# A scaled-row kernel: 16 partitions of the first half tile load through GpSimd's queue, and the last tile's first piece is stored in like parts

### Which function is being tuned?

```python
# B, D = 16384, 2048; all float32
scale = X @ alphas            # alphas [D, 1], so one number for each row
return initial * scale + X + bias
```

### What does the change do?

GpSimd's queue issues four transfers at the start: 8 of 16 parts of the bias, 8 partitions of the first half tile of X, the other 8 parts of the bias, 8 more partitions of X. SyncE loads the other 112 partitions, and ScalarE no longer loads the bias. The first piece of the last tile's store (4 rows of each partition) becomes one transfer of 112 partitions and two of 8, all on SyncE. TensorE waits for both parts of the bias and VectorE, before its loop, for both small loads of X.

```diff
+GROUP = 8
+EVEN = PARTITIONS - 2 * GROUP
...
-            load_x(0, 0)
+            sp.dma_start(x_halves[0:EVEN, 0], tile_of(X, 0)[0:EVEN, half(0)]).then_inc(x_loaded[0], DMA_DONE)
             load_init(0, 0)
             load_x(0, 1)
...
             for first, after in LAST_PIECES:
                 sp.wait_ge(mixes_done, LAST * ROWS + after)
-                sp.dma_start(tile_of(out, LAST)[:, first:after],
-                             init_tiles[:, LAST % SLOTS, first:after]).then_inc(last_stored, DMA_DONE)
+                rows = slice(first, after)
+                source, target = init_tiles[:, LAST % SLOTS, rows], tile_of(out, LAST)[:, rows]
+                if first == 0:
+                    sp.dma_start(target[0:EVEN], source[0:EVEN]).then_inc(last_stored, DMA_DONE)
+                    for p in range(EVEN, PARTITIONS, GROUP):
+                        sp.dma_start(target[p:p + GROUP], source[p:p + GROUP]).then_inc(last_stored, DMA_DONE)
+                else:
+                    sp.dma_start(target, source).then_inc(last_stored, DMA_DONE)
...
-            sp.wait_ge(last_stored, len(LAST_PIECES) * DMA_DONE)
+            sp.wait_ge(last_stored, (len(LAST_PIECES) + 2) * DMA_DONE)
...
         def _(pe):
-            pe.wait_ge(bias_loaded, DMA_DONE)
+            pe.wait_ge(bias_loaded, 2 * DMA_DONE)
...
         def _(dve):
             dve.wait_ge(bias_ready, BANKS)
+            for g in range(2):
+                dve.wait_ge(group_loaded[g], DMA_DONE)
...
         def _(pool):
+            parts = bias.rearrange("(a d) -> a d", a=1).rearrange("p (a d) -> p a d", a=SPRAY)
+            for g in range(2):
+                taken = slice(g * GROUP, (g + 1) * GROUP)
+                pool.dma_start(bias_row[:, taken], parts[:, taken]).then_inc(bias_loaded, DMA_DONE)
+                last = slice(EVEN + g * GROUP, EVEN + (g + 1) * GROUP)
+                pool.dma_start(x_halves[last, 0], tile_of(X, 0)[last, half(0)]).then_inc(group_loaded[g], DMA_DONE)
             pool.wait_ge(bias_ready, BANKS)
...
         def _(act):
             act.dma_start(alphas_row, alphas.rearrange("d a -> a d")).then_inc(alphas_loaded, DMA_DONE)
-            act.dma_start(bias_row, parts_of(bias.rearrange("(a d) -> a d", a=1))).then_inc(bias_loaded, DMA_DONE)
```

More of the change, by code:

```diff
@@ L68, in rec_scale_program @@
         x_loaded = [sem(f"x_loaded{h}") for h in range(HALVES)]
+        group_loaded = [sem(f"group_loaded{g}") for g in range(2)]
         init_loaded = [sem(f"init_loaded{s}") for s in range(SLOTS)]
@@ L208, in _ @@
         def _(act):
-            def parts_of(vector):
-                return vector.rearrange("p (a d) -> p a d", a=SPRAY)
             act.dma_start(alphas_row, alphas.rearrange("d a -> a d")).then_inc(alphas_loaded, DMA_DONE)
-            act.dma_start(bias_row, parts_of(bias.rearrange("(a d) -> a d", a=1))).then_inc(bias_loaded, DMA_DONE)
             for b in range(BANKS):
```

### What did one profiled run look like?

How to read it: one execution, slowest core, us unless ns; L and a number is a source line. 1 busy time by engine, 2 the same in 40 slices (tenths; PEclk the granted TensorE clock), 3 DMA queues, 4 the chain that set the end, 5 groups by cost and what they waited for, 6 DMA issues and landing times.

```text
span 936.7 us, 964 instructions
## 1 busy us (share of the span) xinstructions
PE 14.0 (1%) x16; PEld 5.1 (1%) x16; DVE 792.9 (85%) x449; ACT 3.6 (0%) x5; POOL 287.1 (31%) x68
## 2 busy tenths in 40 slices
PE   5000000000000000000000000000000000000000
PEld 2000000000000000000000000000000000000000
DVE  2989899998897888978889798896988979889793
ACT  1000000000000000000000000000000000000000
POOL 1323333331233312333123332133321333213330
DMA  9999999999999999999999999999999999999998
GB/s 404 448 402 440 438 420 420 435 444 439 425 427 430 448 425 439 423 434 442 434 420 432 435 437 439 442 413 437 449 420 437 442 416 441 445 425 430 427 439 355
DMA packets 9539, 402.68 MB, mean 430 GB/s; under 512 B 1073, under 2 KB 1089, under 8 KB 1089
## 3 DMA queue, kind: packets, MB, share of 16 engines
q1 hardware_dynamic: 9504, 402.66, 99.6%
q10 hardware_dynamic: 34, 0.02, 0.0%
HBM read 268.45 MB, written 134.22 MB: 430 GB/s over the span
## 4 chain that ended last, share of the span: by engine, by line
DVE 46%; DMA 46%; issue 4%; PE 1%; DVEq 1%; SPq 0%; ACT 0%
DMA x_halves<-in_r_X_dram 46%; DVE products L173 18%; DVE init_tiles L191 15%; DVE x_halves L178 13%; PE alphas_all L145 1%; PE products L149 1%; DVE scales L173 1%; DVEq L41 0%; DMA init_tiles<-in_L_rec_alphas_dram 0%; DVEq L160 0%; SPq L94 0%; ACT bias_all L217 0%; DVEq L183 0%; SPq L104 0%; DVEq L185 0%
## 5 line engine op out<-in xcount | busy, mean ns | idle before, releaser
L204 POOL TENSOR_TENSOR x_halves<-x_halves,bias_all 128x2048 f32<-128x2048 f32 x64 | 286.9, 4503 | 621.6 <-DVE scales L173 621.6
L173 DVE CUSTOM_DVE_ANT_0 products<-x_halves,alphas_all 128x2048 f32<-128x2048 f32 x128 | 293.8, 2296 | 82.8 <-DMA x_halves<-in_r_X_dram 63.1
L191 DVE SCALAR_TENSOR_TENSOR init_tiles<-init_tiles,scales,x_halves 128x2048 f32<-128x2048 f32 x128 | 292.4, 2346 | 46.1 <-DMA init_tiles<-in_r_initial_dram 43.8
L178 DVE TENSOR_TENSOR x_halves<-x_halves,bias_all 128x2048 f32<-128x2048 f32 x64 | 203.9, 3225 | 0.0
L173 DVE DVE_READ_ACCUMULATOR2_ANT scales<- 128x1 f32 x128 | 17.9, 140 | 0.0
L145 PE MATMUL alphas_all<-init_tiles,ones 1*128 1x512 f32 x8 | 7.2, 1072 | 2.4 <-DMA init_tiles<-in_L_rec_alphas_dram 2.4
L149 PE MATMUL products<-init_tiles,ones 1*128 1x512 f32 x8 | 7.0, 1056 | 0.0
L149 PEld LDWEIGHTS products<-init_tiles,ones 1*128 1x128 f32 x8 | 2.7, 332 | 4.2 <-issue 3.6
L145 PEld LDWEIGHTS alphas_all<-init_tiles,ones 1*128 1x128 f32 x8 | 2.5, 325 | 5.5 <-issue 5.5
L217 ACT COPY bias_all<-products 128x512 f32<-128x512 f32 x4 | 2.3, 585 | 11.5 <-PE products L149 11.5
L217 ACT ACT_TABLE_LOAD x1 | 1.3, 1283 | 1.9 <-issue 1.9
## 6 DMA issues: line engine op xcount, KB each, us to landing
x_halves<-in_r_X_dram SPq DMA_DIRECT2D x32, 4096.0 KB, 29.5
out_dram<-init_tiles SPq DMA_DIRECT2D x1, 4096.0 KB, 29.4
out_dram<-init_tiles SPq DMA_DIRECT2D x2, 2048.0 KB, 13.5
init_tiles<-in_r_initial_dram SPq DMA_DIRECT2D x16, 29.0
out_dram<-init_tiles SPq DMA_DIRECT2D x15, 51.7
init_tiles<-in_L_rec_alphas_dram ACTq DMA_DIRECT2D x1, 8.0 KB
init_tiles<-in_L_rec_bias_dram ACTq DMA_DIRECT2D x1, 8.0 KB, 7.0
```

Source lines behind the costliest of these rows:

```text
L173: nc.vector.tensor_tensor_reduce(out=products[:], in0=x_halves[:, h, r], in1=alphas_all[:], scale=1.0, scalar=0.0, op0=ALU.mult, op1=ALU.a ...
L178: nc.vector.tensor_tensor(x_halves[:, h, r], x_halves[:, h, r], bias_all[:], ALU.add).then_inc(shifted[h][r], 1)
L191: nc.vector.scalar_tensor_tensor(out=row, in0=row, scalar=scales[:, h, r:r + 1], in1=x_halves[:, h, r], op0=ALU.mult, op1=ALU.add).then_in ...
L204: nc.gpsimd.tensor_tensor(x_halves[:, h, r], x_halves[:, h, r], bias_all[:], ALU.add).then_inc(shifted[h][r], 1)
```

### What were the times without the change?

| | |
|---|---|
| time, median of 3 runs | 937.87 us (937.77 to 937.91) |
| the profiled execution's own time | 938.53 us |
| its span | 936.7 us |
| VectorE busy | 792.9 us, 85% |
| GpSimd busy | 287.1 us, 31% |
| HBM read, written | 268.45 MB, 134.22 MB |
| packets of SyncE's queue | 9504 |
| load of half a tile of X, issue to landing | 29.5 us (median of 32) |
| store of a tile, issue to landing | 51.7 us (median of 15) |

### Did it help?

| | before | after |
|---|---|---|
| time, median | 937.87 us (5 runs, 937.77 to 938.33) | 965.99 us (5 runs, 965.18 to 966.53) |
| the profiled execution's own time, span | 938.53, 936.7 us | 966.53, 964.7 us |
| SyncE's queue: packets, share of the engines' span | 9504, 99.6% | 9504, 98.5% |
| GB/s over the span | 430 | 417 |
| VectorE busy | 792.9 us | 792.9 us |

The account below looks back on a forecast made before the run. The prediction took the DMA stream as the bound: 402.66 MB at 430 GB/s, one queue filling 99.6% of the span. 937.87 + 1.0 (start) + 0.3 (spread) gave about 939; forecast 938.9 us, range 934.0 to 942.0.

Parts of the forecast that it names:

- It moves the same bytes, so its stream still takes 936 us: Whole kernel: the same 402.66 MB at 430 GB/s, so the stream still takes 936 us.
- The bias lands at about 10 us instead of 8.3, VectorE is 1 us late, and that costs 1 us: Start: the bias through GpSimd's queue, partly behind a load of X, lands later and delays VectorE: +1 us.
- The queue runs dry at 67.8 us, and that gap takes the delay nearly whole: At 67 to 69 us: VectorE releases loads and store just as seven half-tile units run out; its delay appears: +1 us.
- Eight engines take both extra parts, and of the 1.2 us I count 0.3: Start: eight engines lag 2.4 us, the others run dry 1.2 us earlier; slow engines set the end, so +0.3 us.
- The strongest way to the other side is that mixed reads and writes go faster: Eight lagging engines read while others write, half a per cent above 430 GB/s: 933.5 us; no separate chance given.
- the full sum: The kernel before plus start delay and uneven spread: 937.87 + 1.0 + 0.3, given as about 939 us.

Follow-up runs that it names:

- 112 + 16: The kernel before, with the last store's first piece as one transfer of 112 partitions and one of 16: 946.23 us against 938.16, ratio 1.0100.

### Why was the prediction wrong?

The forecast was 938.9 us, within 934 to 942; the kernel took 965.99, 28.1 us more than before.

**The main cause.** With transfers of 112 and of 8 partitions the DMA engines' packets take longer, up to several times as long, while the engines stay busy. In the first 30 us the engines moved 6.57 MB instead of 12.60 at the same occupation; the missing 6.03 MB are 14.0 us of the 15.8 lost before the last half tile. At the end the split store brought 12.2 us more, with windows of full share at 252 to 272 GB/s. Each end was confirmed alone: the split store by itself took 949.87 us, the changed start (bias and first half tile) by itself 954.77, against 937.82. GpSimd's queue is not the main cause: with the same three pieces of X all on SyncE's queue and the bias left on ScalarE's, the kernel still took 953.56. There the packets show it directly. Those of 32 KB take 1.21 us in the kernel before; in that run the first 112 took 2.08 in the median, and the last 16, by their place in the queue those of the transfers of 8, 5.16. That it needs no uneven work was shown on another shape: the last store's first piece as two transfers of 64 partitions, in as many packets of the same size and with all engines busy, ran at 236 GB/s instead of 426, and the kernel took 949.42.

The reading that the engines hold each other up at some shared part is an inference. Whether they meet at SBUF's side or at HBM's no run here separates, since the rows in HBM change with the partitions. By the Trainium skill (page SBUF — State Buffer, section Door 1: The DMA port swizzle) partitions 0 to 63 are on 8 of 16 ports. The halved rate of the 64s agrees with that; the sizes elsewhere do not follow from it as closely. The estimate with that table for a first piece of 112 partitions alone was 3 us, and it cost 8.2 (its four runs: 4.6 to 10.1). And behind the small loads of X, packets of 64 KB of a transfer over all 128 partitions took 9.05 to 10.27 us instead of 2.42, which is left unexplained.

**"It moves the same bytes, so its stream still takes 936 us."** This step failed, and all else was small beside it. The bytes were the same, and so was the size of the large packets, but the 430 GB/s were measured on transfers over 128 partitions, and over the changed kernel's span the rate was 417: 936 us became 964.7. A rate measured on one shape was carried to another.

**"The bias lands at about 10 us instead of 8.3, VectorE is 1 us late, and that costs 1 us."** The size of the delay was far off: the bias' two halves took a median of 15.7 us from issue to landing instead of 7.0, the bias matmuls began at 23.58 us and VectorE at 35.12 instead of 17.39. Yet most of the cost was not in this delay. With the same pieces all on SyncE's queue and the bias on ScalarE's, VectorE started 6.2 us sooner than with GpSimd's queue and the time fell by only 1.2 us (954.77 to 953.56). The late start was a symptom of the slow stream, as the stream itself was the limit.

**"The queue runs dry at 67.8 us, and that gap takes the delay nearly whole."** The mechanism exists, but it was a term of about a us beside one of 15. The shares of 0.81 and 0.75 at 67 to 69 us in the kernel before were read as a gap that is not there. The next two windows make up for them:

```profile
69.00:70.00 1.00, 0.00 (x0) 0.00 (x0) 0.00 (x0) 0.00 (x0) 0.00 (x0) 1.00 1.24 492
70.00:71.00 1.00, 0.00 (x0) 0.00 (x0) 0.00 (x0) 0.00 (x0) 0.00 (x0) 1.00 2.35 1016
```

A window of 1 us counts packets of 1.2 and 2.4 us whole where they start. Counted by the time that each packet's record covers, the engines are fully busy from 64 to 72 us. The like point of the changed kernel:

```profile
84.00:86.00 2.00, 0.00 (x0) 0.00 (x0) 1.13 (x1) 0.00 (x0) 0.00 (x0) 1.00 0.34 147
```

Counted in the same way, 1.1 us are missing here between 82 and 88 us; with the changed start alone it is 1.5, and with the three pieces on SyncE's queue 0.3, which accounts for the 1.2 us between those two kernels. So the gap of 1 us that was forecast did come, but by luck in its size: VectorE started 17.7 us late and not 1, and the stream itself was 14.0 us behind by 30 us, so most of the lateness met a stream that was as late.

**"Eight engines take both extra parts, and of the 1.2 us I count 0.3."** The spread was the wrong thing to look at. With one row in eight of the last tile stored as sixteen transfers of 8 partitions, 4 apart, eight engines had 2.4 us more to do by the same arithmetic, and the kernel took 3.1 us more, so spread has about that price; the split store of the change cost 12. Storing 112 partitions alone, evenly over 16 engines, cost 8.2 us.

**"The strongest way to the other side is that mixed reads and writes go faster."** Nothing of it showed. The shortest record of a 32 KB packet is 1.21 us in both kernels, and of a 64 KB packet 2.42, reads and writes together: 27 GB/s for an engine and 433 for 16. The stream of the kernel before was nearly at that rate already. The 933.5 us named for this case are the sum without the 1.0 us of the start, and the forecast of 938.9 lies a little under the full sum, 939.2; neither changes the outcome.

The terms of the sum on the slow side were all waits and order. The prediction asked whether a queue runs dry, never whether the packets themselves would take longer. With the engines busy for 99.6% of the span there was little else that could matter.

### What carries over to other kernels?

When the DMA engines are full, ask first whether a change touches the partition range of any transfer, and only then about queues and gaps: here two pieces of 4 MB out of 403 MB cost 3%. In a kernel like this keep large transfers on all 128 partitions and cut along the rows instead; the kernel before cuts its last store so and keeps 429 GB/s. And read the share beside the GB/s: a low share is a dry queue or an uneven spread, a full share at a low rate is packets that take longer. A share over a stretch no longer than a packet says neither.

### What did the runs show of the hardware?

- Two transfers of 64 neighbouring partitions ran at 236 GB/s with a DMA share of 1.04, one of 128 at 426 with 0.99 (windows of 915 to 920 us).
- In a load of 112 + 8 + 8 partitions on one queue, the packets of 32 KB took 2.08 us for the 112 and 5.16 for the eights, in the median, where 1.21 is normal. The transfer behind, of all 128 partitions, was slowed too: 9.05 to 10.27 us for its first packets of 64 KB instead of 2.42.
- Slow packets stay with a stream for a while: in the changed kernel packets of 64 KB are back at 2.42 us from about 32 us on, though the last small load was issued at 2.96.
- 16 small transfers of 8 neighbouring partitions, with packets of 8 KB, cost only 4.1 us, 1.0 more than with partitions 4 apart, within the error. Four engines meeting for good would have cost 17, by an estimate from the 0.31 us of a normal packet.
- Kernels with such shapes in the last store vary more: 943.91 to 952.02 us in six runs of 112 + 16, against 937.58 to 938.87 for the kernel before on the same chip.
- A bias of 8 KB in two transfers on GpSimd's queue was issued from 1.26 us and let the matmuls begin at 23.58; on ScalarE's queue beside the same slow pieces of X, at 11.93.
